# A two-layer spline graph convolution: 25 successive nodes to a partition, and the start, the layer boundary and the end rearranged

### What does this kernel compute?

```python
def spline_conv(x, src, dst, pseudo, W, root, bias, n_nodes):
    b0 = _quad_basis(pseudo[:, 0]); b1 = _quad_basis(pseudo[:, 1])
    B = (b0[:, :, None] * b1[:, None, :]).reshape(pseudo.shape[0], 9)
    x_src = x[src]
    msg = B[:, 0:1] * (x_src @ W[0])
    for k in range(1, 9):
        msg = msg + B[:, k:k + 1] * (x_src @ W[k])
    return jax.ops.segment_sum(msg, dst, num_segments=n_nodes) + x @ root + bias

h = relu(spline_conv(x, src, dst, pseudo, W1, root1, b1, 3125))
h = relu(spline_conv(h, src, dst, pseudo, W2, root2, b2, 3125))
out = layernorm(x + h)        # over the 64 channels, eps 1e-5
```

### Which lines change?

Node 25*p + j lies in partition p, block j. `x`, `h_dram` and the output so move with 25 (or a chunk's 1 to 4) successive rows to a partition, and the dense product, the relu, the transposes and the zeroing address `acc` with a step of 25 nodes. The zeroing of `acc` goes to three engines; list, x and weight loads change their order; transposed tables are evacuated two banks at once in another order; the basis of the later tiles is made on VectorE in four pieces; gathers have one semaphore for each half of a body; rows come back through VectorE in the first layer; x is centred beside the first dense product, and the second layer's transpose is a product with the centring matrix, so that no mean is taken at the end; the last scaling moves from GpSimd to VectorE. The core of the diff:

```diff
-    XCHUNKS = [(c, min(CB, NB - c)) for c in range(0, NB, CB)]
+    XCHUNKS = [(c, min(2 * CB, NB - c)) for c in range(0, NB, 2 * CB)]
+        def nodes_of(rows, c, m):
+            return rows[..., 0:NODES].rearrange("q (p j) -> q p j", j=NB)[:, :, c:c + m]
-        node_view = lambda a: a.rearrange("(j p) c -> p j c", p=P)
+        node_view = lambda a: a.rearrange("(p j) c -> p j c", p=P)
+        BATCHES = [("src", 0), ("x", 0), ("x", 1), ("x", 2), ("x", 3), ("far", 0), ("rel", 0), ("v", 0), ("v", 1)]
...   # SP: src, dst, x, attr; the weights' loads (moved, unchanged) follow those of base_row
+            load_list(*lists[0], 0, PADS, RG * E)
+            load_tails(0)
+            load_list(*lists[1], 0, PADS, RG * E)
+            load_tails(1)
             sp.dma_start(x_rows[:], node_view(x)).then_inc(s_x, 16)
+            load_list(*lists[2], 0, PADS, RG * E)
+            load_tails(2)
...   # GpSimd
-            nc.gpsimd.memset(acc[0:C], 0.0).then_inc(s_zero, 1)
+            nc.gpsimd.memset(acc[:, 0, :], 0.0).then_inc(s_zero, 1)
+            nc.gpsimd.memset(acc[0:C, KH - 1, 0:NPAD // 2], 0.0).then_inc(s_zero, 1)
...
-                        nc.gpsimd.memset(acc[0:C, :, c * P:(c + m) * P], 0.0).then_inc(s_clear, 1)
+                        planes = acc[:, 0:KH - 1, 0:NODES].rearrange("q k (p j) -> q k p j", j=NB)
+                        nc.gpsimd.memset(planes[:, :, :, c:c + m + m2], 0.0)
+                        nc.gpsimd.memset(nodes_of(acc[0:C, KH - 1], c, m + m2), 0.0).then_inc(s_clear, 1)
...
-                    pool.wait_ge(s_quad, 1)
-                    pool.wait_ge(s_zero, 2)
-                    make_basis(nc.gpsimd, 2, BT, T).then_inc(s_shared, 1)
...   # ScalarE
+            clear(acc[:, 2:KH - 1])
+            evacuate(0)
...
+                    nc.scalar.activation(nodes_of(acc[C:2 * C, KH - 1], c, m),
+                                         ps_d[n // 2][half, 0:m * P].rearrange("c (p j) -> c p j", j=m),
                                          ACT.Relu, bias=bias[l][half, :]).then_inc(s_relu, 1)
+                if l == 1:
+                    nc.scalar.activation(ystd[:, 0:1], eps[:], ACT.Sqrt).then_inc(s_std, 1)
...   # TensorE, turn_back: the transposes of the second layer
+                    last = nc.tensor.matmul(rows, nodes, centre[C:2 * C, :], start=True, stop=True)
...   # multiply
-                    pe.wait_ge(s_picked, body + 2)
                     for g in range(G):
-                        pe.wait_ge(s_rhs[g], body + 1)
+                        pe.wait_ge(s_gather[b][g], i * each + each * (l * QUADS + 1))
+                        if g == G - 1:
+                            pe.wait_ge(s_picked, body + 2)
+                        pe.wait_ge(s_rhs[G - 1], body + 1)
...   # the first picks of a layer; the first body of layer 1 multiplies before it picks on
+                    ready = sum(c < (q + 1) * NQ for c, m in CHUNKS) if l else 0
+                    pe.wait_ge(s_parts, 1 + ready)
                     pick_fifth(l * BODIES, 0, q)
+                    for b in range(Q):
+                        run_body(0, b, rows_first=(b == 0))
...   # the dense product
-                pe.wait_ge(s_acc, l + 1)
+                pe.wait_ge(s_add, (l + 1) * T + 1)
-                                                    acc[:, k, c * P:(c + m) * P], start=(k == 0), stop=(k == KH - 1))
+                                                    nodes_of(acc[:, k], c, m), start=(k == 0), stop=(k == KH - 1))
...   # VectorE
+            nc.vector.memset(acc[:, 1, :], 0.0).then_inc(s_zero, 1)
-                                                float(P * j - MID), None,
+                                                float(j - MID), None,
-            def finish_basis():
-                for i in range(2):
-                    last = make_basis(nc.vector, i, BT, T)
+            def add_basis(piece):
+                each = -(-(T - Q * BT) // Q)
+                first = Q * BT + piece * each
+                end = min(T, first + each)
+                for i in range(3):
+                    last = make_basis(nc.vector, i, first, end)
...   # chunk_rest: rows from PSUM, in ScalarE's keep_rows before
+                nc.vector.tensor_copy(h_rows[:, c:c + m, :], ps_t[n % 4][0:P, 0:m * C].rearrange(
+                    "p (j c) -> p j c", c=C)).then_inc(s_hr, 1)
...   # the memsets of acc at the boundary, and the stop mark
-                nc.vector.memset(acc[C:2 * C, 0:KH - 1, c * P:(c + m) * P], 0.0).then_inc(s_clear, 1)
-                nc.vector.memset(mark[:], 0.0).then_inc(s_acc, 1)
...   # at the end
-                link(nc.vector.tensor_reduce(ysum[:, c:c + m], y, AX, ALU.add))
-                link(nc.vector.tensor_scalar(ysum[:, c:c + m], ysum[:, c:c + m], -1.0 / C, None, ALU.mult))
-                nc.vector.tensor_tensor(y, y, mean, ALU.add).then_inc(s_cent, 1)
+                nc.vector.tensor_tensor(y, y, scale, ALU.mult).then_inc(s_fin, 1)
```

More of the change, by code:

```diff
@@ L182, in spline_gnn_program @@
         s_idx = [sem(f"s_idx{i}") for i in range(Q)]
-        s_gather = [sem(f"s_gather{b}") for b in range(Q)]
+        s_gather = [[sem(f"s_gather{b}_{g}") for g in range(G)] for b in range(Q)]
         s_src16 = sem("s_src16")
@@ L290, in _ @@
                 sp.dma_start(base_row[:, :, g * HALF_SLOT:g * HALF_SLOT + SIZES[g]], bases).then_inc(s_base_r, 16)
+            for l, (Wl, root, b) in enumerate(LAYERS):
+                sp.dma_start(wst[l][0:C], Wl[0:KH].rearrange("k c o -> c k o")).then_inc(s_w, 16)
+                sp.dma_start(wst[l][C:2 * C, 0:K - KH], Wl[KH:K].rearrange("k c o -> c k o")).then_inc(s_w, 16)
+                sp.dma_start(wst[l][C:2 * C, K - KH], root).then_inc(s_w, 16)
+                for half in HALVES:
+                    sp.dma_start(bias[l][half, :], b.rearrange("(c o) -> c o", o=1)).then_inc(s_w, 16)
             load_loop(0)
@@ L343, in gather_body @@
                                                     bass.IndirectOffsetOnAxis(idx[:, b, t:t + 1], 0),
-                                                    ).then_inc(s_gather[b], 16)
-                if l == 0:
-                    gather_body(0, 0)
-                    pool.wait_ge(s_quad, 1)
-                    pool.wait_ge(s_zero, 2)
-                    make_basis(nc.gpsimd, 2, BT, T).then_inc(s_shared, 1)
-                    for b in range(1, Q):
-                        gather_body(0, b)
-                with pool.Fori(1 if l == 0 else 0, QUADS) as j:
+                                                    ).then_inc(s_gather[b][g], 16)
+                with pool.Fori(0, QUADS) as j:
                     for b in range(Q):
@@ L406, in third_next_indices @@
             def third_next_indices(l, j, b, wrap=0):
[L408 to L412, removed]
+                freed, turns = (b - 1) % Q, l * QUADS + (1 if b else 0)
+                for g in range(G):
+                    each = 16 * DMA_TILES[freed][g]
+                    act.wait_ge(s_gather[freed][g], j * each + each * turns)
                 place_indices(j * Q + (b + 3 - wrap), b + 3)
@@ L464, in split_middle, with clear @@
                 nc.scalar.copy(parts[:, c:c + m, 1, :], left).then_inc(s_middle, 1)
-            for n in range(SRC):
-                evacuate(n)
-            act.wait_ge(s_ev, SRC)
+            def clear(part):
+                p, k, n = part.shape
+                nc.scalar.copy(part, zero[0:p, :].rearrange("c (k n) -> c k n", k=1).broadcast_to(
+                    [p, k, n])).then_inc(s_zero_a, 1)
+            act.wait_ge(s_bias, 1)
+            clear(acc[:, 2:KH - 1])
+            evacuate(0)
+            act.wait_ge(s_ev, 1)
             for b in range(Q):
                 place_indices(b, b)
[L471 to L476, removed]
+            act.wait_ge(s_x, 16)
+            split_high(x_rows[:], 0, NB)
+            for n in range(1, XS):
                 evacuate(n)
             split_middle(h_rows[:], 0, NB, 0)
-            for n in range(V, NBATCH):
+            for n in range(XS, NBATCH):
                 evacuate(n)
-            nc.scalar.copy(acc[C:2 * C, 0:KH - 1], zero[C:2 * C, :].rearrange("c (k n) -> c k n", k=1).broadcast_to(
-                [C, KH - 1, NPAD])).then_inc(s_zero_up, 1)
+            clear(acc[0:C, KH - 1:KH, NPAD // 2:NPAD])
             for l in range(2):
@@ L507, in activate @@
                     half = HALVES[n % 2]
-                    nc.scalar.activation(acc[C:2 * C, KH - 1, c * P:(c + m) * P], ps_d[n // 2][half, 0:m * P],
+                    nc.scalar.activation(nodes_of(acc[C:2 * C, KH - 1], c, m),
+                                         ps_d[n // 2][half, 0:m * P].rearrange("c (p j) -> c p j", j=m),
                                          ACT.Relu, bias=bias[l][half, :]).then_inc(s_relu, 1)
-                for n in range(len(CHUNKS) + 3):
-                    if n < len(CHUNKS) and n % 2 == 0:
-                        activate(n)
[L514 to L525, removed]
+                if l == 1:
```

(126 more changed lines are left out.)

168 lines of the change are left out of this document (71 added, 97 removed).

### Where does the old version spend its time?

The page is one execution under the profiler, slowest core; times in us unless marked ns, Lnnn a source line. Parts: engine busy times, 40 slices in busy tenths (PEclk is TensorE's granted clock), DMA queues, the critical chain, the costliest instruction groups (busy, mean ns, idle before and its releaser), DMA issues.

```text
span 1460.3 us, 53101 instructions
## 1 busy us (share of the span) xinstructions
PE 1372.6 (94%) x19848; PEld 1318.2 (90%) x19848; DVE 1178.7 (81%) x5042; ACT 189.5 (13%) x420; POOL 1061.0 (73%) x1063
## 2 busy tenths in 40 slices
PE   3799999999999999999789999999999999999975
PEld 2799999999999999999669999999999999999972
DVE  7988878887797879888667878888898888888863
ACT  5310111011101111010030111011110111011102
POOL 8667777777777777777367777777777777777751
PEclk9999999999999999999889999999999999999987
DMA  4111111111111111112012111111111111111110
GB/s 105 25 37 39 39 39 38 38 40 39 38 38 39 39 39 38 42 37 42 15 43 43 40 39 39 38 40 39 39 40 42 40 39 39 38 40 39 34 24 22
DMA packets 59734, 57.04 MB, mean 39 GB/s; under 512 B 28612, under 2 KB 42612, under 8 KB 59483
## 3 DMA queue, kind: packets, MB, share of 16 engines
q0 software_dynamic: 33152, 34.01, 13.5%
q1 hardware_dynamic: 26428, 21.56, 4.9%
HBM read 53.70 MB, written 1.80 MB: 38 GB/s over the span
## 4 chain that ended last, share of the span: by engine, by line
PE 60%; DVE 15%; issue 11%; POOL 7%; DVEq 3%; DMA 2%; ACT 1%; POOLq 0%; SPq 0%
PE bank L587 49%; PE bank L605 10%; DVE stage L712 7%; POOL xg L342 7%; DVE acc L838 3%; PE bank L649 2%; DVEq L827 2%; DVE rhs L731 2%; DMA xg<-h_dram,idx 2%; DVE stage L679 1%; DVE basis L307 1%; DVE bank L724 0%; DVEq L838 0%; DVE xg L811 0%; DMA stage<-in_src_dram 0%
## 5 line engine op out<-in xcount | busy, mean ns | idle before, releaser
L587 PE MATMUL bank<-parts,stage 125*128 125x192 bf16 x13300 | 1126.5, 247 | 25.1 <-DVE stage L712 18.5
L587 PEld LDWEIGHTS bank<-parts,stage 125*128 125x128 bf16 x13300 | 1094.1, 98 | 37.1 <-DVE stage L712 25.0
L712 DVE TENSOR_SCALAR stage<-src_p 125x640 bf16<-125x640 f16 (+1 forms) x2800 | 822.3, 320 | 8.6 <-PE bank L587 6.2
L342 POOL DMA_INDIRECT xg<-in_x_dram,idx x518 | 515.2, 995 | 173.4 <-issue 163.1
L342 POOL DMA_INDIRECT xg<-h_dram,idx x518 | 506.8, 978 | 165.2 <-issue 160.7
L838 DVE TENSOR_TENSOR acc<-acc,bank 128x40 f32 x1568 | 294.9, 188 | 211.7 <-issue 105.3
L605 PEld LDWEIGHTS bank<-rhs,xg 128*64 128x64 f32 x6272 | 194.9, 139 | 31.8 <-issue 25.4
L605 PE MATMUL bank<-rhs,xg 128*64 128x40 f32 (+1 forms) x6272 | 207.1, 228 | 13.6 <-DMA xg<-h_dram,idx 9.8
L446 ACT COPY xg<-bank 128x320 f32<-128x320 f32 x112 | 46.2, 413 | 1188.4 <-PE bank L587 1188.4
L731 DVE TENSOR_TENSOR rhs<-basis,bank 128x504 f32<-128x504 f32 x224 | 142.1, 676 | 14.8 <-DVE bank L724 0.2
L421 ACT ACTIVATE src_p<-src_b,lane 125x640 f16<-125x640 f16 x110 | 88.4, 804 | 2.9 <-issue 2.3
(11 more groups left out here) (74 smaller groups left out, 158.3 us busy)
## 6 DMA issues: line engine op xcount, KB each, us to landing
src_b<-src_dram SPq DMA_DIRECT2D x84, 156.2 KB
xg<-in_x_dram,idx POOLq DMA_INDIRECT x518
xg<-h_dram,idx POOLq DMA_INDIRECT x518
src_b<-src_dram SPq DMA_DIRECT2D x28, 125.0 KB
x_rows<-in_x_dram SPq DMA_DIRECT2D x1, 781.2 KB
stage<-in_edge_attr_dram SPq DMA_DIRECT2D x1, 768.0 KB
h_dram<-h_rows SPq DMA_DIRECT2D x4, 125.0 KB
out_dram<-h_rows SPq DMA_DIRECT2D x4, 125.0 KB
```

The costliest lines, as they stand in the source:

```text
L342: pool.indirect_dma_start(xg[:, b % 2, t, :], None, table, bass.IndirectOffsetOnAxis(idx[:, b, t:t + 1], 0),).then_inc(s_gather[b], 16)
L587: last = nc.tensor.matmul(ps_p[b % 2][:, r, 0:3 * C], pick[:, j, r * E:(r + 1) * E], parts[:, j].rearrange("p n c -> p (n c)"),  start=(j ...
L712: return nc.vector.tensor_scalar(pick[:, j, 0:n], src_p[:, b % 2, 0:n], float(P * j - MID), None, ALU.is_equal)
```

### How long did it take before?

| | us |
|---|---|
| median of 3 runs | 1462.6 (1461.61 to 1464.01) |
| profiled execution | 1462.09, its span 1460.3, mean granted TensorE clock 0.981 |
| first multiply, second multiply of layer 1 | 55.15, 76.57 |
| dense product of layer 1, of layer 2 begins | 722.89, 1424.11 |
| TensorE / VectorE / GpSimd / ScalarE busy in the span | 94% / 81% / 73% / 13% |

### What was expected?

TensorE was taken to set the pace in both long loops, leaving time only outside them: 1462.6 - 20 (start) - 8 (between the layers) - 4 (end) = 1430.6 us. Predicted 1431 us, range 1418 to 1446.

### What happened to the run time?

The kernel needs nearly the same time, 0.31% less.

The changed kernel takes 1457.24 us (median of 6 runs, 1454.33 to 1459.06) against 1461.87 us of the kernel before beside it: ratio 0.9969, 95% interval 0.9957 to 0.9982. It is faster by 4.6 us, where some 31 us had been forecast. The profiled execution has a span of 1455.2 us, 5.1 us less than before.

A forecast was written before the change was run, and what follows sets the result against it.

The forecast's parts named there:

- The start, forecast at 20 us: Before layer 1's second multiply: shared zeroing, reordered loads and split basis products bring it from 76.57 to 56 us, 20 us gained.
- Four pieces of about 3 us between bodies that have some 2 us of slack each cost about 3: Start of layer 1: 8.39 us of basis products, cut into four pieces between bodies, cost about 3 us.
- The dense matmuls and the relus step over 25 words; I take that as free: Dense part of both layers: the step of 25 words in matmuls and relus costs nothing.
- the way to the other side: Strided operand doubles the dense part (about 18 us a layer), strided memsets delay copies: some 40 us, 1470 us; slower 0.04.
- The other half of that warning: GpSimd's strided memsets hold up VectorE's copies; with the doubled dense part this costs some 40 us.
- The boundary, forecast at 8 us: From layer 1's dense product to layer 2's first pick: shorter path, no VectorE memsets, earlier picks, about 8 us gained.
- The end, forecast at 4 us: Last transposes to last output transfer: VectorE loses three operations per chunk and the table load goes, about 4 us gained.
- TensorE sets the pace in the two long loops, so I look for time only outside: Both long loops: TensorE is busy 98 to 99%, its matmuls unchanged, so gains come only at start, between layers and end.

### Why was the prediction wrong?

The change gained 4.6 us because two of its parts cost what most of the others brought: the basis products, made in four pieces between the first bodies, and the step of 25 nodes in every access to `acc`. With the pieces' work left out the changed kernel took 1441.13 us, with the nodes laid out as before 1445.36 us, with both 1431.13 us; as it is, 1457.24 us. The forecast of 1431 us had priced the pieces at 3 us and the step at nothing.

**The start, forecast at 20 us: right up to the second multiply.** That multiply was put at 56 us and starts at 57.70 us, 18.9 us earlier than before. Sharing out the zeroing did what was said: the cast beside it fell from 8.90 to 0.63 us, the first gather moved from 19.63 to 11.27 us. But some 8 us of the 18.9 us are only put off: the kernel before made the basis products (8.39 us on VectorE) ahead of that multiply, the changed one makes them behind it.

**"Four pieces of about 3 us between bodies that have some 2 us of slack each cost about 3": this step failed.** The pieces' size was right (3.1 us), the slack was not. The prediction gives no source for the 2 us; they are about what VectorE's busy share leaves of a body in the loop before (119.03 of 150 us busy, so an estimated 2.5 us of a body's 12.0 us). But not all of that can be used: behind each of the first three pieces VectorE is idle for 2.35 us, where the code has the register loads of the next body's window positions, which don't count as busy. Without a wait in front they are hidden behind earlier work; the wait at the end of the piece forbids that. From the second to the sixth multiply 62.97 us passed, against 46.74 us before and 48.33 us with the pieces left out, so the pieces cost 14.6 us there and 16.1 us in the kernel's time. With the waits alone moved behind the loads, and all work kept, the kernel took 1449.87 us: 7.4 us of the loss. The other 8.7 us are left to the pieces themselves and the last one's wait; no run parts these two.

**"The dense matmuls and the relus step over 25 words; I take that as free": this step failed.** It was named as the way to the other side, with a doubling and about 18 us a layer, and then priced at nothing. With the nodes laid out as before, and all else of the change kept, the kernel took 1445.36 us, 11.9 us less. TensorE's work from the dense product to the last row product went from 25.4 to 19.6 us in layer 1 and from 33.5 to 21.5 us in layer 2. At a granted clock of 1.00 with and without the step, eight transposes, which load single words as weights, take 2.08 against 1.08 us, 20 dense matmuls with runs of three words 4.02 against 3.38 us, and 20 with runs of two and one 3.47 against 2.32 us (the 3.47 us from the run with the waits moved). In the profiled run of the changed kernel these last took 4.08 and 4.14 us, because the granted clock, 1.00 in the slowed transposes ahead of them, was down to 0.64 and 0.60; with the nodes as before it was 1.00. The Trainium skill, page "SBUF — State Buffer", section "Door 1: The DMA port swizzle", says that SBUF reads run at full bandwidth within lines of 16 bytes and pay for each new line, and that float32 operands can be stepped by up to four words for free. By that rule a step of 25 isn't free and short runs pay most; the trace agrees (1.19 times for runs of three words, 1.50 times for two and one, 1.93 times for single words loaded as weights). The other half of that warning, GpSimd's strided memsets holding up VectorE's copies, doesn't show: a copy of 125x256 at the boundary takes 0.42 us with the step and without.

**The boundary, forecast at 8 us: it lost 2.5 us up to the first gather.** From the dense product to the first gather of layer 2 it took 28.6 us and takes 31.0 us, 25.8 us without the step. The forecast counted to the first pick, which does come earlier (25.3 us behind the dense product in place of 27.1 us, and 19.5 us without the step). In the kernel before the picks were the last to end. Now the first multiply waits for the gathers, which start only when the rows are written to DRAM: TensorE waited 1.58 us for them with all its picks done. The wrong wait was taken for the last one.

**The end, forecast at 4 us: it lost 3.6 us.** From the second dense product to the end of the span it took 36.2 us and takes 39.8 us; without the step 29.8 us. The rearranged end does pay 6.4 us, more than forecast, and the step took 10 us.

**"TensorE sets the pace in the two long loops, so I look for time only outside": half right.** TensorE is busy for 98 to 99% there, but the remainder moved by more than the result. In layer 2 GpSimd's gathers set the pace, in the kernel before as well: from the first gather to the dense product it took 672.7 us before and takes 673.3 us. With one gather less in each body this fell to 659.7 us, and the kernel took 1440.06 us. So of all that is gained ahead of layer 2 only what makes its first gather earlier is kept (9.4 us of the 13.5 us that stand at its second multiply). In layer 1 four bodies fell from about 47.8 to 46.7 us in most of the loop, a gain of 9 us from the sixth multiply to the dense product that the forecast did not have. It made up for part of the two costs; its cause isn't known.

That the kernel without both costs lands on the forecast number is luck. It leaves out basis products that the result needs, and the 31.0 us by which its span is shorter are not the 20, 8 and 4 us of the forecast: 15.4 us come up to the sixth multiply, 9.6 us in the rest of layer 1, 1.2 us at the boundary and 4.7 us at the end.

### What carries over to other kernels?

Slack of an engine is its time between two waits, not one minus its busy share: read what its queue does in the idle time before you put work there, and let a wait for that work stand where its result is used. A layout that makes transfers long can make every read of a matmul's operands short; measure one such matmul before the layout is changed, and weigh the two (here the long rows brought 2.6 us at the start, and the layout as a whole still cost 11.9 us). When such a matmul is compared, compare it at the same granted clock. Of a boundary ask which of two parallel chains, here picks and gathers, releases the next stage, and which of them paces the stage behind it.

### What did the runs show of the hardware?

TensorE's float32 reads of SBUF slow down with a step of 25 words, the more the shorter the contiguous run. At a granted clock of 1.00: 1.19 times for 3 words (20 matmuls in 4.02 against 3.38 us), 1.50 times for 2 and 1 (3.47 against 2.32 us), 1.93 times for weight loads of single words (8 transposes in 2.08 against 1.08 us). For runs of 4 words no stretch at one clock was found, and their price stays open.

VectorE's idle time at the turn of its loop differs between kernels with nearly the same loop body: 5.0 to 5.5 us in most of layer 1 before, 3.4 to 4.1 us in most of it after. Before, TensorE waited 8.6 us for VectorE in layer 1; after, it didn't wait for it. With the single wait for a body's products put back the idle time stayed at 3.7 to 4.1 us. The Trainium skill, page "Runtime: NRT & Kernel Launch", section "Instruction fetch mechanics", says that a taken branch to a target outside the loaded pages stalls for a fetch of the page; no run here shows whether the place of the code in memory is the reason, and this wasn't tried.

A VectorE cast of 98x1024 that ran while GpSimd wrote its 13.42 us memset took 8.90 us; with GpSimd's memsets cut to 2.76 and 1.42 us and over before the cast began, it took 0.63 us, though ScalarE wrote zeros to the same `acc` beside it (a copy of 5.53 us from 2.54 us on).
